# POOL adds the normed dense rows between its fetches in a three-layer graph kernel

## Chip, cores and metric

One core of a Trainium2 chip. The metric is the device time of one launch in microseconds; the times given are the median and the ends of several runs.

## The reference

The input is `x`, 100000 rows of 64 floats, and 25000 edges (`src`, `dst`, sorted by `dst`). The program is two graph layers with a pre-norm and a residual each:

```python
h = maximum(layernorm(x), 0)
x = x + L0(h, src, dst, ...)         # attention over edges, segment softmax by dst
h = maximum(layernorm(x), 0)
x = x + L1(h, ..., src, dst)

def L1(features, ...):               # three rounds over the same edges
    x = out = features
    for l in range(3):
        f1 = relu(x[row] @ nb_W[l] + nb_b[l]); f2 = relu(x[col] @ self_W[l] + self_b[l])
        h = relu(concat([f1, f2]) @ att1_W[l] + att1_b[l])
        mask = clip(sigmoid(h @ att2_W[l] + att2_b[l]) * 1.5 - 0.45, 0, 1)
        vals = mask * degree[row] * degree[col]
        x = segment_sum(vals[:, None] * x[col], row)
        out = out + x
    return out
```

For most of the 100000 rows no edge ends there, and the second half of the program only gives `x + maximum(layernorm(x), 0)`. This "dense" part has to be computed for every row, and rows that edges touch are written over afterwards.

## The kernel before

The edges are put into tiles of 128 slots, four tiles a step, 49 steps (`NC1`). After the sort, the first graph layer and its softmax, `L1_pool`, `L1_sp`, `L1_dve`, `L1_act` and `L1_pe` run the three rounds of `L1`. Each round has an edge network (fetch far rows, three small matmuls, a mask), a row sum, and an aggregation (weigh rows, scan along runs of equal row, turn back, store). Between round l and round l + 1 the rows that round l made are written to a table in DRAM (`layer_rows`), and the far ends of the edges are fetched from it.

This fetching is the **far row stage** of layers two and three. Its work runs on all engines at once, 49 steps each time:

- POOL, in `ahead` called from `L1_pool`: four indirect DMAs a step (line 1108), one tile of 128 rows each, into `far`, a part of the tile `big` that holds all steps. It waits for the table and, after five steps, for the landing of the fetch five steps ago. It waits for no consumer.
- TensorE: turns the fetched rows (line 1526), and does the edge network's matmuls one, two and three steps behind (lines 1536 to 1550). ScalarE: evicts the turned rows (1436) and the matmuls (1441, 1442, 1449).
- VectorE, at the end of `L1_dve`: two reverse scans a step (line 1250) for the first 25 steps, the last of them with one, and then `run_step`, one tile of the dense part: 128 partitions x 8 rows x 64.
- ScalarE, behind its part of the edge network in each step: square (412) and root (417) of a dense tile. SyncE: stores and loads of dense tiles (`run_sp`).

`RUN_A`, `RUN_B` and `RUN_C` are three passes over the 98 dense tiles: A, all of them, in the first graph layer; B (49 tiles) in the far row stage of layer two, C (49 tiles) in that of layer three. A dense tile passes through `run_load` (SyncE, six buffers `eX`), `run_first` on VectorE (reduce, line 384, drain, centre into the buffer `C_`, 386), `run_square` (412), `run_second` (reduce, 391), `run_root` (417), `run_third` on VectorE (reciprocal 396, drain, multiply 401, drain, add to x, 403), and `run_store` (460). `run_step(c)` is third(c), first(c + 2), second(c + 1) in this order on VectorE; the buffers `C_` for B and C are the two halves of the tile `G`, taken in turn. A program orders each engine's instructions as they are written; engines meet at semaphores alone.

Of the kernel before, what the change touches and what calls it, by code (L numbers as in the profile page):

```python
# [9 lines left out]
ALU = mybir.AluOpType  # L10
# [5 lines left out]
N, F = 100000, 64  # L16
# [30 lines left out]
NC1 = T1 // C  # L47
# [19 lines left out]
PADS = (TS16 - T) * TE  # L67
RUN_IDS = [[*range(DCH + 2)], [*range(49)], [*range(49, DCH + 2)]]
FETCHED = 16
BROUGHT = [c for c in range(1, T1 // C) if c % 5 in (0, 3)]  # L70


# [19 lines left out]
def build(nc, a, out):  # L92
    ctx = ExitStack()
    with ctx:
        def sb(name, shape, dt=F32):
            return ctx.enter_context(nc.sbuf_tensor(name, shape, dt))

        def sem(name):
            return ctx.enter_context(nc.semaphore(name))
# [32 lines left out]
        dstat = sb("dstat", [P, 2, 3, RW])  # L132
# [46 lines left out]
        G = sb("G", [P, 2, C, 2, F])  # L179
        XC = sb("XC", [P, 2, C, 2, F])  # L180
        SQ = sb("SQ", [P, 2, C, 2, F])
# [114 lines left out]
        def signal(name):  # L296

            if name not in s:
                s[name] = sem(name)
            return s[name]  # L300
# [32 lines left out]
        def bc(ap, n):  # L333
            return ap.unsqueeze(len(ap.shape)).broadcast_to([*ap.shape, n])
# [7 lines left out]
        def dense_rows(ap, c):  # L342
            if isinstance(c, int):
                return ap[0:P * RW * DCH, :].rearrange("(p c r) f -> c p r f", c=DCH, r=RW)[c]
            return ap[0:P * RW * DCH, :].rearrange("(p c r) f -> c p r f", c=DCH, r=RW)[ds(c, 1)].rearrange("o p r f -> (o p) r f")

        def dense_tail(ap, u):
            return ap[P * RW * DCH:N, :].rearrange("(p u r) f -> u p r f", u=2, r=RW)[u]

        RUN_A, RUN_B, RUN_C = [(name, ids) for name, ids in zip("abc", RUN_IDS)]  # L350

        def lane(tag, c):
            if tag is RUN_A:
                return ("a0", (c + 1) // 2) if c == 0 or c % 2 else ("a1", c // 2 - 1)
            return ("a0", NCH + c + (len(RUN_B[1]) if tag is RUN_C else 0))

        def run_rows(tag, c):
            return (dX if tag is RUN_A else eX)[c % DEPTH]

        def run_buf(tag, c):  # L360
            if tag is RUN_A:
                k = 0 if c == 0 or c % 2 else 1
                return run_rows(tag, c), dC[k], dQ[k], dstat[:, k]
            k = c % 2
            return run_rows(tag, c), G[:, k].rearrange("p c d f -> p (c d) f"), SQ[:, k].rearrange("p c d f -> p (c d) f"), dstat[:, k]

        def run_sum(c):
            return rowstat[:, c % 2, 0]

        def run_scale(tag, c):  # L370
            return dstat[:, 0 if c == 0 or c % 2 else 1, 2] if tag is RUN_A else rowstat[:, c % 2, 1]

        def run_parts(tag, c):
            return P if tag[1][c] < DCH else TAILP

        def run_need(tag, c):
            k = c % DEPTH
            before = sum(len(range(k, len(ids), DEPTH)) for ids in RUN_IDS[:"abc".index(tag[0])])
            return 16 * (before + c // DEPTH + 1)

        def run_first(v, tag, c):
            n, (X_, C_, _, st), (name, i) = run_parts(tag, c), run_buf(tag, c), lane(tag, c)
            v.wait_ge(signal(f"da_in{c % DEPTH}"), run_need(tag, c))
            v.tensor_reduce(run_sum(c)[0:n], X_[0:n], AX.X, ALU.add)
            v.drain()  # L385
            v.scalar_tensor_tensor(C_[0:n], bc(run_sum(c)[0:n], F), -1.0 / F, X_[0:n], ALU.mult, ALU.add).then_inc(signal("dn_cen"), 1)  # L386
# [6 lines left out]
        def run_third(v, tag, c):  # L393
            n, (X_, C_, _, st), (name, i) = run_parts(tag, c), run_buf(tag, c), lane(tag, c)
            v.wait_ge(signal(f"{name}_std"), i + 1)
            v.reciprocal(run_scale(tag, c)[0:n], st[0:n, 2])  # L396
            v.drain()
            if tag is RUN_A:
                v.scalar_tensor_tensor(C_[0:n], centred(c)[0:n], 0.0, bc(st[0:n, 2], F), ALU.max, ALU.mult).then_inc(signal("dn_free"), 1)  # L399
            else:  # L400
                v.scalar_tensor_tensor(C_[0:n], C_[0:n], 0.0, bc(run_scale(tag, c)[0:n], F), ALU.max, ALU.mult)  # L401
            v.drain()
            v.tensor_tensor(X_[0:n], X_[0:n], C_[0:n], ALU.add).then_inc(signal(f"{name}_done"), 1)  # L403

        def run_square(s_, tag, c):
            n, (X_, C_, Q_, st), (name, i) = run_parts(tag, c), run_buf(tag, c), lane(tag, c)
            if tag is RUN_A:
                s_.wait_ge(signal("dn_cen"), c + 1)
                s_.activation(Q_[0:n], centred(c)[0:n], ACT.Square).then_inc(signal(f"{name}_sq"), 1)
            else:  # L410
                s_.wait_ge(signal("dn_cen"), len(RUN_A[1]) + i - NCH + 1)
                s_.activation(Q_[0:n], C_[0:n], ACT.Square).then_inc(signal(f"{name}_sq"), 1)
# [6 lines left out]
        def centred(d):  # L419
            return bank[(3, 6)[d % 2]][:, :].rearrange("p (r f) -> p r f", f=F)  # L420
# [32 lines left out]
        def run_store(sp, tag, dst, c):  # L453
            ids, k = tag[1], c % DEPTH
            name, i = lane(tag, c)
            sp.wait_ge(signal(f"{name}_done"), i + 1)
            if ids[c] >= DCH:
                sp.dma_start(dense_tail(dst, ids[c] - DCH), run_rows(tag, c)[0:TAILP]).then_inc(signal(f"da_out{k}"), 16)
            else:
                sp.dma_start(dense_rows(dst, ids[c]), run_rows(tag, c)).then_inc(signal(f"da_out{k}"), 16)  # L460
# [169 lines left out]

        LOOKED = range(FETCHED, NC1)

# [398 lines left out]
        def rows_in(k):  # L1031
            return PAIRS_IN + 16 * C * len(range(k, FETCHED, RING))

        def ring_need(use, i):
            k = i % RING
            return rows_in(k) + (16 * C) * ((use - 1) * len(range(k, NC1, RING)) + i // RING + 1)

        def ahead(g, use, order, issue):

            for i, c in enumerate(order):  # L1040
                landed = signal(f"ring{i % RING}")
                if i >= RING:
                    g.wait_ge(landed, ring_need(use, i - RING))
                for u in range(C * c, C * c + C):
                    issue(u).then_inc(landed, 16)

        FORWARD, REVERSED = list(range(NC1)), list(range(NC1))[::-1]

# [5 lines left out]

        LOOKUPS = [[c for c in range(NC1) if c not in BROUGHT], [c for c in range(NC1) if c not in BROUGHT], list(range(NC1))]
        LOOKUPS_BEFORE = [sum(map(len, LOOKUPS[:l])) for l in range(LAYERS)]
# [10 lines left out]
        def brought_need(l, i):  # L1067
            k = i % 4
            return 16 * C * (len(range(k, NCH, 4)) + l * len(range(k, len(BROUGHT), 4)) + i // 4 + 1)

        def bring_degrees(g, l, i, top):
            landed = signal(f"n_out{i % 4}")
            if i >= 4:
                g.wait_ge(landed, brought_need(l, i - 4))
            for u in range(C * BROUGHT[i], C * BROUGHT[i] + C):
                g.indirect_dma_start(DCc[:, u:u + 1], None, degree_d, bass.IndirectOffsetOnAxis(ap=pos_i[:, u:u + 1], axis=0),  # L1076
                                     bounds_check=top, oob_is_err=False).then_inc(landed, 16)

        def L1_pool(g, top):
# [12 lines left out]
            cleared = 0  # L1092
            for i in range(len(BROUGHT) + 1):
                if i < len(BROUGHT):
                    bring_degrees(g, 0, i, top)
                upto = max(0, BROUGHT[i] - 3) if i < len(BROUGHT) else NC1
                for c in range(cleared, upto):
# [874 lines left out]
        def _(g):  # L1972
# [45 lines left out]
            def fetch_dst(c):  # L2018
                landed = signal(f"ring{c % RING}")
                if c >= RING:  # L2020
                    g.wait_ge(landed, PAIRS_IN + 16 * C * (c // RING))
                for u in range(C * c, C * c + C):
                    g.indirect_dma_start(farf[:, u:u + 1], None, dstf_d, bass.IndirectOffsetOnAxis(ap=perm1[:, u:u + 1], axis=0),
                                         bounds_check=top, oob_is_err=False).then_inc(landed, 16)
            for c in range(FETCHED):
                fetch_dst(c)
# [28 lines left out]
```

## Time and profile before

| | us |
|---|---|
| median of 3 runs | 2740.86 |
| lowest, highest | 2736.95, 2749.91 |
| span of the profiled execution | 3537.5 |
| busy in it: PE, DVE, ACT, POOL | 1671.9, 1980.5, 1197.4, 1878.2 |
| the first far row stage in it | 444 (2095 to 2539) |

The profile is of one execution. Busy time leaves out waits, semaphores and the issuing of plain DMAs; a busy share is a mean over stages with different limits. The span of the profiled execution is much longer than the timed runs. "Another core or an unknown queue" and "remote" stand for waits for which the profile found no releaser; this kernel has only one core. PE is TensorE, DVE VectorE, ACT ScalarE, POOL GpSimd, SP SyncE; PEld is the weight load. L with a number is a line of the kernel.

### The profile page before, as it was taken

Reading aid. Unit: us, or ns where it says so; the run is one execution under the profiler, and the core shown is the slowest. Engines: PE = TensorE matmul, PEld = TensorE weight load, DVE = VectorE, ACT = ScalarE, POOL = GpSimd, SP = SyncE. Lnnn points to the kernel's source line nnn. Section 1 sums busy time; section 2 is a strip of 40 time slices with the busy share of each in tenths; the row PEclk is TensorE's granted clock in tenths of the full one; section 3 lists DMA queues with packets and bytes.
Section 4 is the critical chain, followed back from the end, with each engine's and each line's share of the span. In section 5 each row is a group of like instructions: output and inputs, shape, how many; then the busy total and the mean of one; then the engine's idle time right before and its main releaser. Section 6 shows DMA issues by size and latency. Waiting matters only on the chain.

```text
span 3537.5 us, 33522 instructions
## 1 busy us (share of the span) xinstructions
PE 1671.9 (47%) x8938; PEld 1263.7 (36%) x8938; DVE 1980.5 (56%) x5467; ACT 1197.4 (34%) x2834; POOL 1878.2 (53%) x1863
## 2 busy tenths in 40 slices
PE   1146665662677724445444652126516311565553
PEld 0145554551455423333333431014405200353332
DVE  6757787888666534444443662128707411687554
ACT  0045554551344312222223651014518200354432
POOL 0076776767556566556565657740170677003665
PEclk9977778775788856666766775559858555797655
DMA  0034443440111131111211231013203200233442
GB/s 6 13 87 114 124 115 114 115 115 25 37 45 52 43 81 47 46 47 50 51 35 30 65 87 27 21 33 113 91 8 86 60 24 24 72 123 97 106 102 73
DMA packets 280383, 230.52 MB, mean 65 GB/s; under 512 B 158166, under 2 KB 210316, under 8 KB 280069
## 3 DMA queue, kind: packets, MB, share of 16 engines
q1 hardware_dynamic: 222725, 188.32, 18.8%
q0 software_dynamic: 57472, 40.06, 5.3%
q8 instruction: 75, 1.23, 0.1%
q14 instruction: 111, 0.91, 0.1%
HBM read 155.70 MB, written 84.44 MB: 68 GB/s over the span
## 4 chain that ended last, share of the span: by engine, by line
DVE 31%; another core or an unknown queue 27%; issue 13%; PE 10%; ACT 8%; DVEq 7%; DMA 2%; POOL 2%; SPq 1%; ACTq 1%
PE bank L1575 3%; DVE den L403 2%; DVE den L399 2%; DVE XC L587 2%; DVE dstat L391 2%; DVE regs L403 1%; DVE G L401 1%; DVE XC L577 1%; DVE G L386 1%; DVE den L1385 1%; DVE big L1719 1%; DVEq L385 1%; DVE stat L575 1%; ACT den L1479 1%
## 5 line engine op out<-in xcount | busy, mean ns | idle before, releaser
L1108 POOL DMA_INDIRECT big<-layer_rows,late x392 | 396.2, 1011 | 234.7 <-issue 118.7
L1115 POOL DMA_INDIRECT out<-G,scat_i x196 | 193.7, 988 | 318.8 <-DVE G L1414 260.5
L1999 POOL DMA_INDIRECT regs<-in_x,G x200 | 214.7, 1074 | 230.9 <-DVEq L1851 170.3
L1088 POOL DMA_INDIRECT G<-x_after_layer,own_i x196 | 199.0, 1015 | 190.2 <-DVE VS L1225 132.9
L1076 POOL DMA_INDIRECT late<-degree_factors,late x152 | 152.0, 1000 | 272.9 <-DMA degree_factors<-den 229.7
L2008 POOL DMA_INDIRECT regs<-in_x,G x200 | 220.8, 1104 | 136.8 <-DVE G L542 82.6
L682 POOL DMA_INDIRECT x_after_layer<-big,scat_i x200 | 196.9, 985 | 157.1 <-DVE big L851 101.1
L396 DVE RECIPROCAL bank<-dstat 128x8 f32<-128x8 f32 (+1 forms) x98 | 20.0, 204 | 431.7 <-issue 358.0
L1575 PE MATMUL bank<-regs,SQ 99*128 99x256 bf16 x1308 | 232.0, 349 | 58.5 <-issue 37.5
L1536 PE MATMUL bank<-big,regs 128*128 128x256 f32 x294 | 129.2, 531 | 261.7 <-issue 142.7
L1088 POOL DMA_INDIRECT G<-x_after_layer,far_i x196 | 198.1, 1011 | 62.6 <-issue 62.6
L1385 DVE SCALAR_TENSOR_TENSOR den<-steps,late,bank 128x256 f32<-128x256 f32 x436 | 182.3, 474 | 75.6 <-remote 41.2
L1575 PEld LDWEIGHTS bank<-regs,SQ 99*128 99x128 bf16 x1308 | 157.5, 124 | 117.9 <-issue 46.3
L1479 ACT ACTIVATE den<-big,VAL 128x64 f32<-128x64 f32 x588 | 154.8, 334 | 129.4 <-remote 88.7
L1600 PE MATMUL bank<-ident,big 128*128 128x128 f32 x294 | 78.6, 360 | 246.4 <-ACT TS L1462 127.8
L1398 DVE TENSOR_TENSOR_SCAN big<-regs,big,bank 128x256 f32<-128x256 bf16 x144 | 107.5, 747 | 151.8 <-remote 94.7
L1544 PE MATMUL bank<-den,regs 128*128 128x256 f32 x294 | 118.5, 493 | 130.0 <-issue 109.2
L441 PE MATMUL bank<-regs 128*128 128x128 f32 x784 | 132.3, 320 | 90.6 <-DVE den L399 69.9
L1267 DVE SCALAR_TENSOR_TENSOR regs<-bank,late,steps 128x256 f32<-128x256 f32 x196 | 84.1, 479 | 146.0 <-remote 139.9
L1536 PEld LDWEIGHTS bank<-big,regs 128*128 128x128 f32 x294 | 59.5, 251 | 285.7 <-issue 148.5
L1550 PE MATMUL bank<-den,regs 128*98 128x256 f32 x294 | 102.3, 433 | 122.0 <-issue 109.7
L1522 PE MATMUL bank<-ident,XC 128*128 128x128 f32 x196 | 48.0, 392 | 228.8 <-DVEq L1226 154.8
(425 smaller groups left out, 5305.4 us busy)
## 6 DMA issues: line engine op xcount, KB each, us to landing
den<-in_x SPq DMA_DIRECT2D x96, 256.0 KB
x_after_layer<-den SPq DMA_DIRECT2D x96, 256.0 KB
regs<-x_after_layer SPq DMA_DIRECT2D x96, 256.0 KB
out<-regs SPq DMA_DIRECT2D x96, 256.0 KB
XC<-row_of_far_degree SPq DMA_DIRECT2D x109, 128.0 KB
layer_rows<-TS SPq DMA_DIRECT2D x98, 128.0 KB
regs<-row_of_edge SPq DMA_DIRECT2D x83, 128.0 KB
regs<-sought SPq DMA_DIRECT2D x49, 196.0 KB
```

The costliest lines, as they stand in the source:

```text
L441: ins = pe.matmul(bank[(3, 6)[d % 2]][:, q * P:(q + 1) * P], XT[d % 2][:, q * P:(q + 1) * P], CM, start=True, stop=True)
L682: g.indirect_dma_start(x1_d, bass.IndirectOffsetOnAxis(ap=scat_i[0][:, u:u + 1], axis=0), big2[:, u, :], None, bounds_check=top, oob_is_er ...
L1076: g.indirect_dma_start(DCc[:, u:u + 1], None, degree_d, bass.IndirectOffsetOnAxis(ap=pos_i[:, u:u + 1], axis=0), bounds_check=top, oob_is_ ...
L1088: g.indirect_dma_start(G[:, b, grp // 2, grp % 2, :], None, x1_d, bass.IndirectOffsetOnAxis(ap=ix[:, u:u + 1], axis=0), bounds_check=top, ...
L1108: ahead(g, l, REVERSED, lambda u, l=l: g.indirect_dma_start(far[:, tile_of(u // C, u % C), :], None, xt_d[l - 1], bass.IndirectOffsetOnAxi ...
L1115: g.indirect_dma_start(out, bass.IndirectOffsetOnAxis(ap=scat_i[1][:, u:u + 1], axis=0), SUM[b][:, k, :], None, bounds_check=top, oob_is_e ...
L1385: v.scalar_tensor_tensor(PICK[k], steps[:, :], far_c[:, u:u + 1], bank[2 + 2 * (j % 2) + k // 2][:, (k % 2) * 256:(k % 2) * 256 + 256], AL ...
L1479: ins = s_.activation(Z[b][:, k, :], far[:, C * c + k, :], ACT.Copy, scale=VAL1[:, C * c + t:C * c + t + 1])
L1536: pe.matmul(bank[2 + b][:, 0:256], wb[:, 0, l, :], ownT[:, 256 * c:256 * c + 256], start=True, stop=True)
L1575: ins = pe.matmul(bank[2 + 2 * b + k // 2][:, (k % 2) * 256:(k % 2) * 256 + 256], OH[b][0:RB1 + 1, k * P:(k + 1) * P], TAB[0:RB1 + 1, part ...
L1999: g.indirect_dma_start(GR[:, c % DEEP, k, 0, :], None, a["x"], bass.IndirectOffsetOnAxis(ap=own0[:, c * C + k:c * C + k + 1], axis=0), bou ...
L2008: g.indirect_dma_start(GR[:, c % DEEP, k, 1, :], None, a["x"], bass.IndirectOffsetOnAxis(ap=far0[:, c * C + k:c * C + k + 1], axis=0), bou ...
```

## The change

In passes B and C the add of line 403 moves from VectorE to POOL. POOL's `ahead` does the add of step i - 3 behind the four fetches of step i, and the last three adds behind the last fetch. POOL waits for the normed rows (`dn_normed`) before each add; SyncE's store waits for the add (`dn_added`). The normed rows get a third buffer, `XC[:, 0]`, and VectorE, before it begins `run_first` on a tile, waits until the add that last read that buffer is done. Pass A is as before, apart from the line's place.

```diff
+BEHIND = 3
@@ run_buf
             k = c % 2
-            return run_rows(tag, c), G[:, k].rearrange("p c d f -> p (c d) f"), SQ[:, k].rearrange("p c d f -> p (c d) f"), dstat[:, k]
+            C_ = (G[:, 0], G[:, 1], XC[:, 0])[c % 3].rearrange("p c d f -> p (c d) f")
+            return run_rows(tag, c), C_, SQ[:, k].rearrange("p c d f -> p (c d) f"), dstat[:, k]
@@ run_first
             v.wait_ge(signal(f"da_in{c % DEPTH}"), run_need(tag, c))
+            if tag is not RUN_A and added_before(tag, c) > 0:
+                v.wait_ge(signal("dn_added"), added_before(tag, c))
@@ run_third
             else:
-                v.scalar_tensor_tensor(C_[0:n], C_[0:n], 0.0, bc(run_scale(tag, c)[0:n], F), ALU.max, ALU.mult)
+                v.scalar_tensor_tensor(C_[0:n], C_[0:n], 0.0, bc(run_scale(tag, c)[0:n], F), ALU.max, ALU.mult).then_inc(signal("dn_normed"), 1)
+                return
             v.drain()
             v.tensor_tensor(X_[0:n], X_[0:n], C_[0:n], ALU.add).then_inc(signal(f"{name}_done"), 1)
+
+        def run_place(tag, c):
+            return c + (len(RUN_B[1]) if tag is RUN_C else 0)
+
+        def added_before(tag, c):
+            return c - 2 if tag is RUN_B else len(RUN_B[1]) + max(0, c - 2)
+
+        def run_added(g, tag, c):
+            n, (X_, C_, _, _) = run_parts(tag, c), run_buf(tag, c)
+            g.wait_ge(signal("dn_normed"), run_place(tag, c) + 1)
+            g.tensor_tensor(X_[0:n], X_[0:n], C_[0:n], ALU.add).then_inc(signal("dn_added"), 1)
@@ run_store
-            sp.wait_ge(signal(f"{name}_done"), i + 1)
+            if tag is RUN_A:
+                sp.wait_ge(signal(f"{name}_done"), i + 1)
+            else:
+                sp.wait_ge(signal("dn_added"), run_place(tag, c) + 1)
@@ ahead
                 for u in range(C * c, C * c + C):
                     issue(u).then_inc(landed, 16)
+                if i >= BEHIND:
+                    run_added(g, (RUN_B, RUN_C)[use - 1], i - BEHIND)
+            for i in range(NC1 - BEHIND, NC1):
+                run_added(g, (RUN_B, RUN_C)[use - 1], i)
```

## Rows read from the trace of the kernel before

**Rows 1.** The page's head: span, then busy time, share and instructions of each engine.

```profile
span 3537.5 us, 33522 instructions
PE 1671.9 (47%) x8938; PEld 1263.7 (36%) x8938; DVE 1980.5 (56%) x5467; ACT 1197.4 (34%) x2834; POOL 1878.2 (53%) x1863
```

**Rows 2.** The page's chain of waits that ended last: shares of the span by engine.

```profile
DVE 31%; another core or an unknown queue 27%; issue 13%; PE 10%; ACT 8%; DVEq 7%; DMA 2%; POOL 2%; SPq 1%; ACTq 1%
```

**Rows 3.** Waits, 2090 to 2480 us: who waited for whom, us, times, longest.

```profile
DVE bank L396 <- issue: 180.4, 8, 28.2
...
ACT den L1449 <- remote: 68.3, 7, 10.4
ACT den L1436 <- remote: 66.9, 8, 10.7
ACT den L1441 <- remote: 66.0, 8, 10.1
...
DVE bank L384 <- DMA regs<-x_after_layer: 2.9, 1, 2.9
```

**Rows 4.** POOL's groups by line: busy us, mean ns, idle before and its releaser.

```profile
L1099 POOL MEMSET big<- 128x256 f32 x49 | 14.6, 326 | 26.3 <-ACT den L1479 26.3
...
L1983 POOL CAST steps<-big 128x256 f32<-128x256 int32 x1 | 0.4, 398 | 0.1
...
L1978 POOL MEMSET ident<- 128x128 f32 x1 | 0.2, 195 | 0.0
```

**Rows 5.** Timeline of POOL, 0 to 12 us: start us, length us, engine, line, operation.

```profile
0.24 0.10 POOL L2042 MEMSET const-float32-0.0<- 128x1 f32 x1 [0.24 <-issue]
...
3.74 0.26 POOL L1988 TENSOR_SCALAR_AFFINE_SELECT big<-big 98x98 f32<-98x98 f32 x1
```

**Rows 6.** Timeline of POOL in the first far row stage: two fetches that follow each other.

```profile
2179.60 1.00 POOL L1108 DMA_INDIRECT big<-layer_rows,late  x1 [0.30 <-issue]
2180.90 1.00 POOL L1108 DMA_INDIRECT big<-layer_rows,late  x1 [0.30 <-issue]
```

**Rows 7.** Waits of POOL over the whole execution.

```profile
POOL regs L1999 <- DVEq L1851: 170.3, 1, 170.3
...
POOL big L1099 <- ACT den L1479: 26.3, 14, 3.4
```

**Rows 8.** Busy time by stretch: a row sum, an aggregation, the first far row stage.

```profile
1921.00:1950.00 29.00, 10.79 (x44) 7.90 (x45) 13.74 (x32) 11.80 (x21) 0.00 (x0) 0.70 0.07 20
1950.00:2095.00 145.00, 91.72 (x557) 71.06 (x555) 91.23 (x341) 101.04 (x301) 90.60 (x125) 0.78 0.33 70
2095.00:2539.00 444.00, 170.26 (x588) 119.42 (x588) 204.63 (x342) 114.18 (x297) 198.99 (x196) 0.68 0.21 62
```

**Rows 9.** Timeline of VectorE: a step with two scans, then a step without.

```profile
2375.26 0.18 DVE L396 RECIPROCAL bank<-dstat 128x8 f32<-128x8 f32 x1
2375.51 0.69 DVE L401 SCALAR_TENSOR_TENSOR G<-G,bank 128x512 f32<-128x512 f32 x1
2376.28 0.69 DVE L403 TENSOR_TENSOR regs<-regs,G 128x512 f32<-128x512 f32 x1
...
2380.53 0.18 DVE L396 RECIPROCAL bank<-dstat 128x8 f32<-128x8 f32 x1
...
2442.16 0.21 DVE L396 RECIPROCAL bank<-dstat 128x8 f32<-128x8 f32 x1 [0.37 <-ACT dstat L417]
...
2446.24 0.21 DVE L396 RECIPROCAL bank<-dstat 128x8 f32<-128x8 f32 x1 [0.37 <-ACT dstat L417]
```

**Rows 10.** Line 403 over the whole execution: ns min/median/max, first and last start, forms.

```profile
L403 DVE TENSOR_TENSOR regs<-regs,G x98: 691/693/737, 2105.9 to 3202.3; 128x512 f32<-128x512 f32 x96, 106x512 f32<-106x512 f32 x2
```

**Rows 11.** Timeline of POOL in an aggregation: memsets between two indirect DMAs.

```profile
1959.48 1.00 POOL L1076 DMA_INDIRECT late<-degree_factors,late  x1 [0.30 <-issue]
1960.46 0.59 POOL L1099 MEMSET big<- 128x256 f32 x2
1961.21 1.01 POOL L1076 DMA_INDIRECT late<-degree_factors,late  x1 [0.16 <-issue]
```

## The prediction and its working

> **What bounds the kernel now.** I read the head of the page first. The profiled execution spans 3537.5 us [rows 1], the median of the runs shown is 2740.86 us: the recorded execution is 797 us longer than the timed one. The page gives no other time of that execution than its span, so a sum in microseconds can be made against it, but where the extra 797 us sit has to be settled before any row is used. The shares of the chain of waits answer that: 27% of the span, some 955 us, is time for which the profile can name no engine [rows 2]. Inside the stage that the change touches, the waits say what these are: ScalarE waits ten microseconds at a time, three times a step, and VectorE then stands still for 28 us [rows 3], while every fetch of POOL goes on at its own pace. My reading is that nearly all of this belongs to the recording; a count supports it. POOL ran 1863 instructions [rows 1]; without 49 memsets [rows 4] and the 18 small ones of its first four microseconds (the first and the last of them stand in [rows 5]) that leaves 1796 indirect DMAs. They start 1.30 to 1.31 us apart (1.00 us and a gap of 0.30 [rows 6]); I count with 1.305. 1796 x 1.305 = 2344 us. POOL's wait before the first one is 170 us [rows 7] after some 4 us of set-up, together 2518 us. That leaves 223 us of the median for all stretches in which POOL has nothing to issue: three row sums of about 29 us each with POOL at 0.00, and two aggregations of about 145 us, of which POOL's 76 DMAs fill 99 [rows 8], make some 180. So the timed kernel is very nearly the length of POOL's queue, and has little room left for the unnamed waits. This is an estimate by elimination and not a row.
>
> The stage itself (a "far row stage", once ahead of layer two and once ahead of layer three) lasts 444 us in the profile the first time [rows 8]; the second is alike. Stripped of the unnamed waits it has two limits. POOL: 4 fetches of 1.305 us are 5.22 us a step, 49 steps are 256 us. VectorE: while it still has two scans a step, a step takes 5.28 us (reciprocal to reciprocal, 2380.53 less 2375.26) and is full; later, without scans, 4.08 us (2446.24 less 2442.16) [rows 9]. 24 steps with two scans, one with a single scan (about 4.5) and 24 without make 24 x 5.28 + 4.5 + 24 x 4.08 = 229 us. POOL's 256 us are the longer; VectorE lags in the first half by 0.06 us a step and has caught up in the second. So I take POOL as the bound of this stage in the timed runs, by 27 us in 256.
>
> **The change part by part.** *VectorE's add goes (line 403).* 49 instructions a stage of 0.693 us (half of the 98 in [rows 10]); with the wait for the drain before it the step shortens by 0.76 us (the distance from the multiply's start to the add's, 2376.28 less 2375.51 [rows 9]). 49 x 0.76 = 37 us a stage leave VectorE: its 229 us become about 191. They are off the path if POOL is the bound, so I put the gain at nothing; the cover is POOL's 256 us, and if that cover is gone the gain is at most 2 x 37 = 75 us.
>
> *POOL gets the add.* 49 a stage, of which 46 stand between fetches and three behind the last fetch. No row shows POOL adding two tensors. From below: a memset of 128x256 takes 0.326 us and one of 128x128 0.195 us [rows 4], 1.02 ns an element and 0.06 us for each instruction, so 512 elements that are only written take 0.59 us. A cast of 128x256 with one input takes 0.398 us [rows 4], 1.30 ns an element beside that 0.06, so 0.73 us for 512, and twice that, 1.46 us, if a second input takes as long again. The same add on VectorE, 0.69 us [rows 10], lies between these ends. I take 1.10 us, the middle of 0.73 and 1.46, because the operation reads twice what the cast reads and writes the same. What it costs the queue is less than its length: two memsets of together 0.59 us between two DMAs move the next DMA from 1.305 to 1.73 us behind the last (1961.21 less 1959.48 [rows 11]), so 0.43 us, because the 0.30 us gap behind a DMA shrinks to 0.16 us. An add so costs its length less 0.16: 0.94 us, and I add 0.02 us for its own wait: 0.96 us. Bounds 0.45 and 1.32 us. 46 x 0.96 = 44 us a stage, on the path.
>
> The Trainium skill speaks against this move: its GPSIMD Engine Reference, section 4.1 (Engine selection), gives plain two-input elementwise work to VectorE, as GpSimd is about twice as slow; section 3.1 gives 4497 ns for an add of 2048 elements, so by an estimate of a quarter of it 1.12 us here, and the sum would come out the same within 2 us. No row before the change shows it.
>
> *The waits.* POOL, before add i, waits until VectorE has normed the rows of step i, and it does so behind the fetches of step i + 3. Queued behind that wait are the fetches of step i + 4 and all after them. VectorE, before centring step i + 2 into the third buffer, waits for add i - 1. Queued behind it: the reduce and scans of the next step, and so the scans that TensorE needs. The loop from add i - 2 to normed rows i holds two reduces, a centring, two scans, a reciprocal and a multiply, about 4.9 us by the starts in [rows 9]; the add of step i comes two POOL steps later, 2 x 6.2 - 1 = 11.4 us. So neither wait is reached late, 6 us to spare, and I put both at nothing within the stage. SyncE's store of step i now stands behind the add at step i + 3, and the load for step i + 5 behind that store: 2 POOL steps, 12 us, before VectorE wants it, against 2.9 us for the first load of the stage [rows 3]. Nothing there either.
>
> *The end of the stage.* The last fetch is followed by adds 45 to 48; VectorE may centre the last tile only after add 45, and ScalarE's last steps stand behind its root. That is one add and some 2 us later than before: 3 us a stage.
>
> *The third buffer* lies in XC[:, 0], where the next use is behind the stage; it costs nothing by itself.
>
> Sum: 2 x (44 + 3) = 94 us. Against the timed median 2741 + 94 = **2835 us**; against the recorded span the same 94 us could not be read off, since its unnamed waits would change with POOL's pace. With the bounds of the add (2 x 46 x 0.45 = 41 and 2 x 46 x 1.32 = 121, the end at 0 to 10 us a stage) 2782 to 2882.
>
> A second page bears on the price: SBUF - State Buffer, section "Who interferes with whom", says that a VectorE instruction with two inputs in SBUF keeps out a GpSimd instruction that reads SBUF. Here that would be the scans, two a step of 0.75 us for 24 steps, so by it at most 2 x 24 x 0.75 = 36 us more, 2871 us; no row before the change shows the two together.
>
> **The rivals.** *VectorE is the bound, and the kernel gets faster.* The 1.305 us of a DMA on POOL come from the recorded execution. If a fetch takes less without the recorder, VectorE's 229 us set the stage before. The point from which it decides is 49 x (4d + 0.96) = 229, d = 0.93 us. At d = 0.8 POOL's step is 4.16 us, VectorE's in the first half 4.52: 25 x 4.52 + 24 x 4.16 = 213 us, 16 less a stage, **2709 us**. For it: VectorE has no gap in the first half of the stage after the fetches end [rows 9], and it has the largest busy time of all engines [rows 1]. Against it: the count above, which with d = 0.8 would leave another 900 us of the median (1796 x 0.5) without a cause, and the evenness of 1.00 us a fetch. Chance 0.11.
>
> *No change.* The same mechanism with d between 0.93 and 0.98: what POOL takes up is what VectorE gave up, 2741 us give or take 10. Chance 0.06. With d from 0.98 to 1.1 it ends between 2755 and 2782: chance 0.05.
>
> *The handshake is late.* If the ten-microsecond waits [rows 3] also exist in the timed runs, POOL now stands in them as VectorE does, where before it ran ahead freely. It decides once normed rows take longer than the 11.4 us above. POOL's waits on another engine in the middle of its DMAs (26.3 us in 14 for memsets [rows 7]) average 1.9 us; at every one of 92 adds that is 175 us more, **3010 us**. Against it: the count leaves no such waits. Chance 0.05. That the change doesn't do what it says, an add that costs POOL nothing, would need the add to last 0.16 us; the memsets speak against it, and it is in the 0.06 for no change.
>
> **How the numbers follow.** My forecast, POOL's queue longer by 92 adds and the two ends, holds 0.73 and gives 2835 us. Slower by over 0.5% (about 14 us, what a measurement of this kernel can tell from no change) is 0.73 + 0.05 + 0.05 = 0.83; within 0.5% 0.06; faster 0.11. The range takes in 2782 to 2882 and reaches down through the case to 2755 and half of no change, 2745, and up to 2890. Left out are the faster case, half of no change and the late handshake.
>
> **What would show it.** In the profile of the changed kernel: POOL rows of about 1.1 us, 98 of them, with the next DMA about 0.16 us behind each; line 403's VectorE rows in lines of regs<-regs,G gone, and the multiply of line 401 followed directly by the reduce of line 384; VectorE waiting on POOL before it centres, POOL waiting on VectorE hardly at all once TensorE's waits are set aside. In the recorded execution, though, POOL will be held up by VectorE where it ran ahead before, because there the ten-microsecond waits do exist; its span may go either way and proves little. I am wrong if the add is under 0.3 us net, if the timed kernel is at or below 2741 us (then VectorE was the bound, and a kernel with only its add removed would be faster by tens of microseconds), or if it exceeds 2890 us (then the handshake or the scans hold POOL up).

## The result and the profile after

The changed kernel takes 2839.2 us (median of 4 runs, 2836.5 to 2840.8), the kernel before 2742.2 us: a ratio of 1.0353, 95% interval 1.0333 to 1.0373, 97 us slower. The recorded execution of the changed kernel spans 2837.0 us, so this time the rows of the profile add up to the timed run. The recording shown ahead of the prediction was a disturbed one; a second recording of the same kernel (the first experiment below) spans 2738.1 us, has no unnamed waits, and is what the rows of after are compared with from here on.

The head of the page and the shares of the chain of waits, kernel after (they answer to [rows 1] and [rows 2]):

```profile
span 2837.0 us, 33519 instructions
PE 1626.7 (57%) x8938; PEld 1272.1 (45%) x8938; DVE 1916.4 (68%) x5369; ACT 1210.8 (43%) x2834; POOL 1989.7 (70%) x1961
...
POOL 54%; issue 18%; DVE 9%; PE 8%; ACT 3%; DVEq 3%; DMA 3%; SPq 1%; ACTq 0%; POOLq 0%
```

POOL has 98 instructions more and VectorE 98 fewer than in [rows 1]. The chain has POOL in it for 54% of the span and no unknown queue at all.

One step of POOL's queue in the first far row stage, timeline of the kernel after (start, length; it answers to [rows 6] and [rows 11]):

```profile
1849.12 1.00 POOL L1131 DMA_INDIRECT big<-layer_rows,late  x1 [0.31 <-issue]
1850.42 1.02 POOL L1131 DMA_INDIRECT big<-layer_rows,late  x1 [0.30 <-issue]
1851.74 1.00 POOL L1131 DMA_INDIRECT big<-layer_rows,late  x1 [0.30 <-issue]
1852.76 1.27 POOL L419 TENSOR_TENSOR regs<-regs,XC 128x512 f32<-128x512 f32 x1
1854.19 1.01 POOL L1131 DMA_INDIRECT big<-layer_rows,late  x1 [0.16 <-issue]
```

The add begins where a gap would have been, lasts 1.27 us, and the next fetch follows 0.16 us behind it. From fetch to fetch across an add it is 2.45 us (1854.19 less 1851.74), without one 1.30 us: an add costs the queue 1.15 us. Over all 90 adds that stand between fetches the mean is the same.

POOL's fetches in the first stage and in the second, and all adds, kernel after (ns min/median/max, first and last start). The adds that read the buffers in `G` stand for all; the 32 that read `XC` last as long. The two lines in the middle are what POOL waited for ahead of an add, the last one who waited for the adds:

```profile
L1131 POOL DMA_INDIRECT big<-layer_rows,late x196: 992/999/1214, 1780.7 to 2087.9; - x196
```

```profile
L1131 POOL DMA_INDIRECT big<-layer_rows,late x196: 991/997/1034, 2230.7 to 2537.5; - x196
```

```profile
L419 POOL TENSOR_TENSOR regs<-regs,G x66: 1266/1272/1280, 1801.6 to 2545.3; 128x512 f32<-128x512 f32 x65, 106x512 f32<-106x512 f32 x1
...
  DVE XC L405: 4.7, 2
  DVE G L405: 1.9, 2
...
  DVE bank L388: 225.5, 92
```

POOL itself waited for VectorE at 4 of its 98 adds, 6.6 us in all. VectorE waited for POOL at 92 centrings, 225.5 us in all, and POOL, which sets the stage, was not late for that.

### The profile page after: what moved, and what is told of

Its sections match the earlier page's. It is cut to its first block, busy times and chain, and to the rows that moved or that the text cites. A ratio compares the mean times of both kernels' runs of the same rounds, so it can differ in the third digit from the quotient of the medians.

```text
span 2837.0 us, 33519 instructions
## 1 busy us (share of the span) xinstructions
PE 1626.7 (57%) x8938; PEld 1272.1 (45%) x8938; DVE 1916.4 (68%) x5369; ACT 1210.8 (43%) x2834; POOL 1989.7 (70%) x1961
## 4 chain that ended last, share of the span: by engine, by line
POOL 54%; issue 18%; DVE 9%; PE 8%; ACT 3%; DVEq 3%; DMA 3%; SPq 1%; ACTq 0%; POOLq 0%
POOL big L1131 14%; POOL G L1111 13%; POOL regs L2031 7%; POOL regs L2022 7%; POOL out L1138 7%; POOL regs L419 4%; POOL late L1099 2%; PE bank L1025 2%; DVE big L1742 2%; PE bank L1598 1%; DVEq L1741 1%; ACT den L1502 1%; PE bank L1034 1%; PE bank L1016 1%; DMA layer_rows<-TS 1%
## 5 line engine op out<-in xcount | busy, mean ns | idle before, releaser
L2022 POOL DMA_INDIRECT regs<-in_x,G x200 | 203.5, 1017 | 231.0 <-DVEq L1874 170.4
L1598 PE MATMUL bank<-regs,SQ 99*128 99x256 bf16 x1308 | 220.6, 337 | 88.5 <-ACT SQ L1494 83.8
L2031 POOL DMA_INDIRECT regs<-in_x,G x200 | 221.2, 1106 | 62.8 <-issue 60.3
L388 DVE TENSOR_REDUCE bank<-regs 128x8 f32<-128x512 f32 (+1 forms) x98 | 68.0, 694 | 231.4 <-POOL regs L419 225.5
L1549 PE MATMUL bank<-ident,big 128*128 128x128 f32 x196 | 51.4, 354 | 263.7 <-DMA big<-layer_rows,late 263.7
L611 ACT ACTIVATE SQ<-XC 128x512 f32<-128x512 f32 x99 | 62.3, 629 | 291.5 <-DVE XC L596 291.4
L457 PEld LDWEIGHTS bank<-regs 128*128 128x128 f32 x784 | 115.7, 227 | 131.5 <-issue 130.3
L1549 PEld LDWEIGHTS bank<-ident,big 128*128 128x128 f32 x196 | 23.5, 168 | 315.4 <-issue 315.4
L548 PE MATMUL bank<-regs 128*128 128x196 bf16 x800 | 124.8, 299 | 27.6 <-DVE regs L564 24.4
L428 ACT ACTIVATE SQ<-G 128x512 f32<-128x512 f32 x66 | 41.3, 629 | 227.9 <-DVE G L390 227.9
L1560 PE MATMUL bank<-den,regs 128*128 128x256 f32 x294 | 137.9, 567 | 0.0
```

What stands on the lines that cost most here:

```text
L457: ins = pe.matmul(bank[(3, 6)[d % 2]][:, q * P:(q + 1) * P], XT[d % 2][:, q * P:(q + 1) * P], CM, start=True, stop=True)
L1560: pe.matmul(bank[2 + b][:, 256:512], wb[:, 1, l, :], FT[b], start=True, stop=True).then_inc(signal("h_m1"), 1)
L1598: ins = pe.matmul(bank[2 + 2 * b + k // 2][:, (k % 2) * 256:(k % 2) * 256 + 256], OH[b][0:RB1 + 1, k * P:(k + 1) * P], TAB[0:RB1 + 1, part ...
L2022: g.indirect_dma_start(GR[:, c % DEEP, k, 0, :], None, a["x"], bass.IndirectOffsetOnAxis(ap=own0[:, c * C + k:c * C + k + 1], axis=0), bou ...
L2031: g.indirect_dma_start(GR[:, c % DEEP, k, 1, :], None, a["x"], bass.IndirectOffsetOnAxis(ap=far0[:, c * C + k:c * C + k + 1], axis=0), bou ...
```

## The experiments

**The kernel before, recorded again.** No edit.

> The kernel before, unchanged, for a second recording. Theory (POOL's queue is the bound, the unnamed waits belong to one recording): about 2742 us, and if the recording is free of the unnamed waits, the first far row stage takes 254 us from its first fetch to its last (195 x 1.305) plus about 7 us until the row sum, with fetches starting 1.30 us apart, and VectorE's last add within some microseconds of the last fetch. Rival (VectorE is the bound): VectorE's line 403 goes on for tens of microseconds behind the last fetch. If the waits come again, the span is again near 3500 us and nothing is settled.

2739.9 us, span 2738.1 us. The same views as above, for this recording: shares of the chain, the fetches of the two stages, VectorE's line 403 in the first.

```profile
POOL 53%; issue 19%; DVE 10%; PE 8%; ACT 4%; DVEq 4%; DMA 2%; SPq 1%; ACTq 0%; POOLq 0%
```

```profile
L1108 POOL DMA_INDIRECT big<-layer_rows,late x196: 992/997/1459, 1779.4 to 2038.9; - x196
```

```profile
L1108 POOL DMA_INDIRECT big<-layer_rows,late x196: 992/997/1392, 2177.9 to 2434.7; - x196
```

```profile
L403 DVE TENSOR_TENSOR regs<-regs,G x49: 692/693/725, 1789.6 to 2045.4; 128x512 f32<-128x512 f32 x49
```

The ten-microsecond waits of [rows 3] are gone and so is the unknown queue of [rows 2]. VectorE's last add begins 6.5 us behind the last fetch (2045.4 less 2038.9): it runs along with POOL and has no backlog. POOL is the bound of the stage, as read. But the fetches take 259.5 and 256.9 us from first to last, not the 254 that 195 x 1.305 gives, and some of them last up to 1.46 us. With 307.2 and 306.8 us after, the two stages have grown by 47.7 and 50.0 us, together 97.7 of the 98.9 us between the two spans: the difference lies between first and last fetch.

**VectorE's add left out of the kernel before.**

```diff
-                v.scalar_tensor_tensor(C_[0:n], C_[0:n], 0.0, bc(run_scale(tag, c)[0:n], F), ALU.max, ALU.mult)
+                v.scalar_tensor_tensor(C_[0:n], C_[0:n], 0.0, bc(run_scale(tag, c)[0:n], F), ALU.max, ALU.mult).then_inc(signal(f"{name}_done"), 1)
+                return
```

> The kernel before without VectorE's add in passes B and C: those rows of the output are x alone. 98 adds of 0.69 us and their drains, 75 us of VectorE's work, are gone and nothing takes their place. Theory (POOL's queue is the bound of the far row stages): 2742 us less at most 10 for the ends of the two stages, ratio to before 0.996 to 1.000. Rival (VectorE is the bound): 2667 us, ratio 0.973.

2740.3 us, ratio 0.9992 (0.9982 to 1.0001). 75 us of VectorE's work are gone and the time stays within 5 us. VectorE is not the bound.

**POOL's add left out of the changed kernel, its waits kept.**

```diff
-            g.tensor_tensor(X_[0:n], X_[0:n], C_[0:n], ALU.add).then_inc(signal("dn_added"), 1)
+            g.sem_inc(signal("dn_added"), 1)
```

> The changed kernel, in which POOL only counts dn_added up where it would add: those rows of the output are x alone. All waits of the handshake, the third buffer and the later store stay. Theory (the price is the length of the adds in POOL's queue): 2742 to 2750 us, ratio to before 1.000 to 1.003, nearly all of the 97 us gone. Rival (the price is the handshake: POOL, VectorE and SyncE waiting for each other): at least half of the 97 us stay, 2790 us or more. Rival (VectorE was the bound): below 2710 us.

2737.0 us, ratio 0.9988 (0.9976 to 1.0001), 5 us below the theory's span, with an interval that reaches no change. The whole slowdown goes with the arithmetic. The handshake, the third buffer and the later stores cost nothing that can be measured.

**POOL's add twice.**

```diff
+            if run_place(tag, c):
+                g.wait_ge(signal("dn_added"), run_place(tag, c))
+            g.tensor_tensor(four(XC[:, 1])[0:n], X_[0:n], C_[0:n], ALU.add)
             g.tensor_tensor(X_[0:n], X_[0:n], C_[0:n], ALU.add).then_inc(signal("dn_added"), 1)
```

> The changed kernel, in which POOL adds each tile twice, once into a spare half of XC that nobody reads, and then as before; the output is that of the kernel. Theory (POOL's queue): each of 92 adds between fetches costs its length again, 1.2 to 1.3 us since no gap behind a fetch is left to hide in, so 2839 + 115 = 2954 us, ratio to before 1.075 to 1.080. Rival (the price is the handshake, the length of the add matters little): 2839 to 2870 us.

2951.7 us, ratio 1.0761 (1.0743 to 1.0779); 112 us more than with one add. Of these 110 lie between first and last fetch of the two stages, which hold 90 of the adds: 1.22 us for each. Timeline of POOL:

```profile
1855.82 1.00 POOL L1134 DMA_INDIRECT big<-layer_rows,late  x1 [0.30 <-issue]
1856.84 1.27 POOL L421 TENSOR_TENSOR XC<-regs,G 128x512 f32<-128x512 f32 x1
1858.06 1.27 POOL L422 TENSOR_TENSOR regs<-regs,G 128x512 f32<-128x512 f32 x1
1859.48 1.02 POOL L1134 DMA_INDIRECT big<-layer_rows,late  x1 [0.16 <-POOL regs L422]
```

The second add begins 1.22 us after the first. The price is the length of the work in POOL's queue, once and twice.

**Why some fetches of the kernel before are long.** Timeline of POOL, then of VectorE, in the second recording of the kernel before:

```profile
1843.68 0.99 POOL L1108 DMA_INDIRECT big<-layer_rows,late  x1 [0.30 <-issue]
1844.98 1.43 POOL L1108 DMA_INDIRECT big<-layer_rows,late  x1 [0.30 <-issue]
1846.71 1.39 POOL L1108 DMA_INDIRECT big<-layer_rows,late  x1 [0.30 <-issue]
1848.40 0.99 POOL L1108 DMA_INDIRECT big<-layer_rows,late  x1 [0.30 <-issue]
```

```profile
1844.01 1.59 DVE L1250 TENSOR_TENSOR_SCAN big<-regs,big 128x256 f32<-128x256 bf16 x2
...
1846.54 0.69 DVE L403 TENSOR_TENSOR regs<-regs,G 128x512 f32<-128x512 f32 x1
```

Each long fetch begins while VectorE runs an instruction with two inputs in SBUF (the on-chip memory in which these tiles lie), the second scan or the add, and ends 0.81 us behind the scan's end (1845.60 to 1846.41) or 0.87 us behind the add's (1847.23 to 1848.10). The fetches on either side of the pair are 0.99 us long. So it is in both stages of this recording: 62 fetches begin inside such an instruction more than 0.2 us before its end, and 60 of them end 0.80 to 0.87 us behind it (the other two began within 0.06 us of its start); none that begins outside of one is longer than 1.01 us. The edit takes both kinds out of the kernel before (line 403 as in the run without VectorE's add):

```diff
-                            v.tensor_tensor_scan(ownT[:, lo:hi][:, ::-1], sameB[:, lo + 1:hi + 1][:, ::-1], ownT[:, lo:hi][:, ::-1],
-                                                 ownT[:, hi:hi + 1] if c < NC1 - 1 else 0.0, ALU.mult, ALU.max).then_inc(signal("h_own"), 1)
+                            v.tensor_reduce(bank[7][:, 100:101], ownT[:, lo:hi], AX.X, ALU.add).then_inc(signal("h_own"), 1)
```

> The kernel before without VectorE's add in passes B and C and with each of the 98 reverse scans of the far row stages replaced by a reduce of the same 256 columns into PSUM, so that in these stages VectorE runs no instruction with two inputs in SBUF; the output lacks the added rows and the scans' maxima. Theory (in the kernel before, some fetches last 1.1 to 1.46 us in place of 1.00 because they begin while VectorE runs an instruction with two inputs in SBUF): no fetch over 1.08 us, first to last fetch 254 us in both stages (259.5 and 256.9 in the kernel before), and the time 4 to 8 us below 2742. Rival (the long fetches come from something else, the dense transfers for example): 10 to 20 fetches a stage stay long, 257 to 260 us.

2733.5 us, ratio 0.9967 (0.9954 to 0.9980), 9 us less, where the theory had 4 to 8. All 392 fetches of the two stages:

```profile
L1109 POOL DMA_INDIRECT big<-layer_rows,late x392: 992/997/1014, 1774.8 to 2425.9; - x196
```

No fetch is longer than 1.014 us, and each stage takes 253.6 us from first to last fetch. So VectorE's two-input instructions cost the kernel before 5.9 us in the first stage and 3.2 in the second, 9 us in all, through POOL's queue. The reduce also writes PSUM, the memory of the tile `bank`, where the scan wrote SBUF, but the write is not the cause: 123 fetches of this run begin while VectorE runs line 386 or 401, which write SBUF from one input in SBUF and one in PSUM, and they last 1.00 us at most. With the add alone left out, fetches stay long (up to 1.46 us, the stages 258.9 and 257.3 us): the scans suffice.

In the changed kernel the scans are still there, but only one of 392 fetches is longer than 1.08 us (1.21 us, the maximum above). VectorE now starts each step when POOL's add ends, and its scans always fall at the same place in POOL's step. The pair that answers to the fetches of 1849.12 to 1851.74 above, timeline of VectorE after:

```profile
1849.88 1.59 DVE L1273 TENSOR_TENSOR_SCAN big<-regs,big 128x256 f32<-128x256 bf16 x2
```

The one fetch that begins inside it (1850.42) begins 0.22 us before the first of the two scans ends, and lasts 1.02 us: 0.22 and the same 0.80 behind the end of the scan. The place of the scans makes these fetches short, and nothing in the change aimed at that.

**VectorE adds too, at the time of POOL's add.**

```diff
                 v.scalar_tensor_tensor(C_[0:n], C_[0:n], 0.0, bc(run_scale(tag, c)[0:n], F), ALU.max, ALU.mult).then_inc(signal("dn_normed"), 1)
+                if c < len(tag[1]) - 3:
+                    v.tensor_tensor(flat8(XC, 1), late[:, 0:512], late[:, 76:588], ALU.add)
                 return
```

> The changed kernel, in which VectorE, behind the multiply that releases POOL's add, also adds two static tiles of 128x512 in SBUF into a spare half of XC; the output is that of the kernel. VectorE waits for POOL's add behind it anyway. Theory (an instruction of VectorE with two inputs in SBUF and one of POOL that reads SBUF keep each other out): POOL's add begins 0.3 to 0.4 us later or lasts that much longer, 92 x 0.35 = 32 us, 2871 us, ratio to before 1.045 to 1.050. Rival (they run side by side): 2839 us, ratio 1.033 to 1.037, adds of 1.27 us.

2855.5 us, ratio 1.0412 (1.0390 to 1.0435): 16 us more, between the two. Timeline of POOL, then of VectorE:

```profile
1853.36 1.00 POOL L1133 DMA_INDIRECT big<-layer_rows,late  x1 [0.30 <-issue]
1854.37 1.28 POOL L421 TENSOR_TENSOR regs<-regs,XC 128x512 f32<-128x512 f32 x1
1855.81 1.29 POOL L1133 DMA_INDIRECT big<-layer_rows,late  x1 [0.16 <-issue]
```

```profile
1853.88 2.33 DVE L407 TENSOR_TENSOR XC<-late 128x512 f32<-128x512 f32 x1
```

In 44 of the 92 steps, those with scans, the two adds meet, as here. They do not run side by side, but the one that waits is VectorE: its add lasts 2.33 us in place of 0.69 and ends at 1856.21, 0.56 us after POOL's add, which is neither late nor long. In all 44 it ends 0.56 us behind POOL's add, and once, where it began only 0.15 us before that add, it lasts 1.98 us. POOL pays afterwards: the fetch that follows runs into the rest of VectorE's add and lasts 1.29 us, and one of the next begins inside a scan and lasts 1.11 us: 22 x 0.4 us a stage. In the other 48 steps VectorE's add is over before POOL's begins, and lasts 0.69 us. The first stage takes 315.9 us and the second 315.4, 8.7 and 8.6 more than with the change alone, which are the 16 us. The theory was right that the two exclude each other and wrong on who is held.

**Two buffers in place of three.**

```diff
-            C_ = (G[:, 0], G[:, 1], XC[:, 0])[c % 3].rearrange("p c d f -> p (c d) f")
+            C_ = G[:, k].rearrange("p c d f -> p (c d) f")
...
-            return c - 2 if tag is RUN_B else len(RUN_B[1]) + max(0, c - 2)
+            return c - 1 if tag is RUN_B else len(RUN_B[1]) + max(0, c - 1)
```

> The changed kernel without the third buffer: normed rows lie in the two halves of G in turn, and VectorE waits one add further before it centres. Theory (the loop from an add through centring, scans and multiply to the next normed rows takes about 4.9 us, and with two buffers it must fit between one add and the next, 6.4 - 1.3 = 5.1 us): POOL waits for VectorE only by tenths of a microsecond, 2839 to 2850 us. Rival (the loop is longer than read from starts of the trace): POOL waits at each add, by 92 x 1 us or more, 2930 us or above.

2854.4 us (2844.8 to 2854.7), ratio 1.0397 (1.0370 to 1.0425), above the theory's 2839 to 2850. From first to last fetch the stages take 307.5 and 307.0 us, as with three buffers: inside the stage the loop fits. What a missing third buffer costs stands behind the last fetch, where the adds follow each other with no fetches between:

```profile
2092.13 0.99 POOL L1131 DMA_INDIRECT big<-layer_rows,late  x1 [0.30 <-issue]
2093.14 1.28 POOL L419 TENSOR_TENSOR regs<-regs,G 128x512 f32<-128x512 f32 x1
2097.99 1.27 POOL L419 TENSOR_TENSOR regs<-regs,G 128x512 f32<-128x512 f32 x1 [3.57 <-DVE G L405]
2102.84 1.27 POOL L419 TENSOR_TENSOR regs<-regs,G 128x512 f32<-128x512 f32 x1 [3.57 <-DVE G L405]
```

There an add waits 3.57 us for its normed rows; POOL waited 15.6 us in all, against 6.6 with three buffers. From the first stage's last fetch to the second stage's first it is 148.9 us, against 142.8, and from the second's last fetch to the end of the span 304.7 against 299.5. The other 4 us of the longer span stand ahead of the first fetch, where the edit changes nothing. So the waits are 9 us of the 15; the rest is not shown to come from the buffer.

## Why the prediction was right, and which terms were not

**The bound.** Right. POOL's queue sets both stages: the second recording has VectorE at its side without backlog, and 75 us taken from VectorE alone move the kernel by 2 us with an interval that reaches no change. The estimate that the timed kernel has no room for the unnamed waits holds too; a recording without them spans 2738 us, as long as the timed runs, and its fetches start 1.30 us apart as in the disturbed one. So the rival that rested on shorter fetches outside the recording falls: d is 1.30 us, far from 0.93.

**POOL's add.** The mechanism was right and the size was off. It lasts 1.27 us, not 1.10, inside the bounds of 0.59 and 1.46. The rule taken from the memsets, length less 0.16 us of gap and 0.02 us for the wait, nearly held: 1.27 less 0.14 is 1.13, measured 1.15. The term of 0.96 us so became 1.15. The count was off by one: 45 adds a stage stand between fetches and not 46, as add 45 is behind the last fetch (which starts at 2087.9 us, with four adds behind it from 2088.9 on); the prediction's paragraph on the end of the stage has it there too. 2 x 46 x 0.96 = 88 us became 2 x 45 x 1.15 = 103.5, 15 us more. The Trainium skill (GPSIMD Engine Reference, sections 3.1 and 4.1) has GpSimd about twice as slow; the traces agree with 1.27 us to 0.69, 1.84 times, and the estimate from its figure scaled to 512 elements was 1.12 us, a little under the row.

**VectorE's add goes, "the gain at nothing".** For the add itself this held: without it the kernel before is not measurably faster, and its two stages keep 9.0 us of lengthened fetches (258.9 and 257.3 us, less twice 253.6). What the prediction has no term for is that VectorE's two-input instructions are paid for on POOL, in fetches lengthened by up to 0.46 us, 9 us over both stages, and that the change gives nearly 8 of them back by moving the scans to another place in POOL's step. A fetch of 1505 ns stood in the first far row stage of the disturbed trace too, against the "evenness of 1.00 us a fetch" that the prediction counted on.

**The waits.** Right in their price: 6.6 us of waiting on POOL, none of it between fetches, and no measurable cost of the handshake. "Neither wait is reached late" held for POOL alone: VectorE, the faster of the two, stood at its wait for POOL's add 92 times, 225.5 us in all, and had that time to spare. The loop of 4.9 us is about right: with two buffers it takes 4.7 us from the end of an add (1851.40) to the normed rows (1856.11), which fits into one step of POOL less an add, 5.1 us, and POOL does not wait between fetches.

**The ends.** I put 3 us on each. From the last fetch of the first stage to the first of the second it is 142.8 us against 139.0, 3.8 more; from the last fetch of the second to the end of the span 299.5 against 303.3, 3.8 less. Runs without any add in these stages have 139 to 147 us at the first place, so the first difference is within what these runs scatter and does not show the 3 us. At the second they have about 302; the shorter end was not expected and its cause is open.

**The sum.** 94 us was 2 x (44 + 3). By the traces it is 103.5 for the adds (90 x 1.15), less 9.1 for the long fetches of the kernel before, plus 3.3 for fetches of the changed kernel that are a little longer than in the run with one-input instructions (the 90 behind an add by 0.02 us each, the 48 that begin inside a scan by 1.4 us together), plus nothing for the two ends together and 1.3 for a later start of the first stage: 99.0, against 98.9 between the two spans (2837.0 less 2738.1). The adds were 15 us short; the fetches and the ends were 12 us the other way. That the total came out within 3 us of the median's 97 is partly luck.

**The scans against the add.** The Trainium skill's page SBUF - State Buffer, section "Who interferes with whom", had the scans keep POOL's add out, at a price put at 36 us; with both scans of a step, 0.75 us each, in both stages it would have been 72. Neither came, because in the changed kernel they never meet: POOL's add ends before VectorE starts the step that has the scans, and all adds last 1.26 to 1.28 us. Where an add of VectorE was made to meet POOL's, one kept the other out, as that page of the Trainium skill says. That page's section "SBUF: two separate sides" lets the one that starts first have the shared ports to its end, and this does not agree with the recorded starts: VectorE's add began at 1853.88, POOL's at 1854.37, and VectorE's was the one held. Why is open. A fetch of POOL was running when VectorE's add began, but that alone does not hold it: in 47 of the other 48 steps it begins during a fetch as well, and lasts 0.69 us. That VectorE's two-input instructions hold up POOL's indirect DMAs too is what the run with one-input instructions shows; that it is their list of indices, in SBUF, which has to wait, is argued from the kernel's text and was not measured.

**The forecast of the recording.** I expected the recorded execution of the changed kernel to be held up by ten-microsecond waits. It had none. They belonged to that one recording and not to the kernel; what causes them was not tried.

## What to carry to other kernels

When a queue that only issues is the bound, look for the price of an instruction put between its issues in its length less the gap it fills (here 1.27 us less 0.12), however idle the engine that loses the work would have been; read the distance between starts, not the busy share. Before putting a term at nothing, look for issues of that queue that are longer than the others, and at what the other engines run when these begin: work can be off the path on its own engine and still be paid for in the queue that is the bound. A profile whose span is over a quarter longer than the timed runs can still be used, if a count of the bounding engine's instructions reaches the timed median without the waits that no row names.

## What was not expected of the hardware

- An indirect DMA issued by POOL that normally lasts 1.00 us lasts up to 1.46 us when it begins while VectorE runs an instruction with two inputs in SBUF. It then ends 0.80 to 0.87 us behind the end of that instruction; one that begins only 0.22 us before that end lasts 1.02 us. In the far row stages of the kernel before that is 9 us of 516; without such instructions none of 392 exceeds 1.014 us.
- POOL's add of 128x512 in float32 lasts 1.27 us, and two in a row start 1.22 us apart; across an add the fetches are 1.15 us further apart.
- An add of VectorE that met one of POOL lasted 2.33 us in place of 0.69 (43 of 44 times, once 1.98) and ended 0.56 us behind POOL's, which was unchanged at 1.28.

No version here beats the kernel before with the full result. The most that the lengthened fetches of these two stages could give back is the 9 us of the run with one-input instructions, 0.3%.
